# Loading the K/V down-projection weights as float32 with a casting DMA, in place of a bf16 copy made first

### What does this kernel compute?

```python
q  = (h @ Wq.T)                    # h = layernorm(x)
kc = (h @ Wk_down.T)               # 256 columns
vc = (h @ Wv_down.T)               # 256 columns
lat = concatenate([kc, vc], -1)    # per head; 512 columns: the stage that is changed
k, v = k_cmp @ Wk_up.T, v_cmp @ Wv_up.T      # the two halves of lat
x = x + layernorm(causal_attention(q, k, v) @ Wo.T)
x = x + layernorm(ffn(layernorm(x)))  # base_W, top-2 gate, lora_A, lora_B
```

### What does the change do?

The conversion of `WKVD4` into the DRAM copy `WKVDB` is left out, and the first stage loads `WKVD4` itself. The load is issued by GpSimd and casts float32 to bf16 on its way into SBUF; it no longer waits for a conversion. Every block loads the four groups anew, as before.

```diff
     conv_jobs = []
-    for i in range(4):
-        conv_jobs.append((sCVK, WKVDB[i], WKVD4[i]))
     for i in range(32):
         conv_jobs.append((sCVQ, WQB[i], WQ4[i]))
...
-    wkvdb_rd = sCVK.v + 4 * 16
...
         for cg in range(4):
             wp = cg % 2
-            W(SYN, (tS, wp_free[wp]), (sCVK, wkvdb_rd))
-            srcw = WKVDB[cg].rearrange("c p ch -> p c ch")
+            W(GPS, (tS, wp_free[wp]))
+            srcw = WKVD4[cg].rearrange("c p ch -> p c ch")
             dstw = WP[wp][:, 0:32 * 128].rearrange("p (c ch) -> p c ch", c=32, ch=128)
-            wm = sWPs[wp].inc(SYN.dma_start(out=dstw, in_=srcw), 16)
+            wm = sWPs[wp].inc(GPS.dma_start(out=dstw, in_=srcw), 16)
```

### What did one profiled run look like?

How to read it: one execution, slowest core, us unless ns; L and a number is a source line. 1 busy time by engine, 2 the same in 40 slices (tenths; PEclk the granted TensorE clock), 3 DMA queues, 4 the chain that set the end, 5 groups by cost and what they waited for, 6 DMA issues and landing times.

```text
span 5574.7 us, 37114 instructions; the slowest of 8 cores (5535.6 to 5574.7 us)
## 1 busy us (share of the span) xinstructions
PE 3020.1 (54%) x13056; PEld 1195.5 (21%) x13056; DVE 1527.4 (27%) x2250; ACT 1031.5 (19%) x977; POOL 86.1 (2%) x162
## 2 busy tenths in 40 slices
PE   0000000222222339798998288087999899895494
PEld 0000000000001114232334133033333233242242
DVE  0000000121221110266621401301666666503203
ACT  0000000011111110254500200100554454401101
POOL 4000000000000000000000000000000000000000
PEclk9999999966666669899999599599999999997697
DMA  9999999644444445400045155355000000163364
GB/s 121 111 110 111 109 121 111 125 143 142 129 136 143 132 139 151 106 1 1 16 112 146 44 153 142 139 144 146 21 1 1 1 1 1 22 169 83 88 170 136
DMA packets 542322, 540.37 MB, mean 97 GB/s; under 512 B 286512, under 2 KB 528176, under 8 KB 528704
## 3 DMA queue, kind: packets, MB, share of 16 engines
q1 hardware_dynamic: 524736, 411.68, 25.6%
q0 software_dynamic: 17408, 126.33, 19.5%
HBM read 579.76 MB, written 125.83 MB: 127 GB/s over the span
## 4 chain that ended last, share of the span: by engine, by line
PE 50%; another core or an unknown queue 14%; DMA 10%; DVE 8%; SPq 6%; ACT 6%; issue 3%; DVEq 2%; POOLq 0%; ACTq 0%; POOL 0%
PE psz L445 7%; SPq L218 6%; PE pss L480 5%; DVE BSTAT L194 5%; PE psa L739 4%; PE psb L354 4%; PE psb L739 4%; PE psa L568 4%; PE psb L568 4%; PE psa L354 4%; PE psb L452 3%; PE psa L452 3%; ACT UTM L210 3%; PE psa L291 2%
## 5 line engine op out<-in xcount | busy, mean ns | idle before, releaser
L291 PE MATMUL psa<-UFMA,WPa 128*128 128x512 bf16 x512 | 132.7, 425 | 1715.4 <-DMA WPa<-WKVDB 1713.8
L488 ACT ACTIVATE PTD<-pss 128x1024 bf16<-128x1024 f32 x768 | 741.9, 1023 | 662.8 <-PE pss L480 662.4
L494 DVE TENSOR_TENSOR PTD<-PTD,M 128x2048 bf16<-128x2048 bf16 x384 | 470.6, 1225 | 420.0 <-ACT PTD L488 420.0
L480 PE MATMUL pss<-QFM,KFM 128*128 128x512 bf16 x1536 | 403.8, 380 | 68.4 <-ACT PTD L488 45.5
L291 PEld LDWEIGHTS psa<-UFMA,WPa 128*128 128x128 bf16 x512 | 53.8, 107 | 1793.2 <-issue 1747.1
L194 DVE BATCH_NORM_STATS2 BSTAT<-XAb 128x6 f32<-128x512 f32 x160 | 96.9, 678 | 1118.6 <-DMA XAb<-X 1049.0
L206 ACT ACTIVATE STAT<-STAT 128x1 f32<-128x1 f32 x64 | 13.1, 204 | 2091.1 <-DVEq L204 2091.1
L445 PE MATMUL psz<-PTD,E 128*16 128x512 bf16 x1536 | 396.0, 380 | 0.2 <-DVE ACC L467 0.2
L354 PE MATMUL psa<-UFMA,WPa 128*128 128x512 bf16 x1024 | 231.3, 385 | 271.7 <-DMA WPa<-WQB 265.8
L739 PE MATMUL psa<-QFM,WPa 128*128 128x512 bf16 x1024 | 230.9, 384 | 28.0 <-DMA WPa<-BWBMB 28.0
L568 PE MATMUL psa<-QFM,WPa 128*128 128x512 bf16 x1024 | 229.8, 383 | 5.0 <-DVE QFM L518 2.2
(11 more groups left out here) (115 smaller groups left out, 2424.8 us busy)
## 6 DMA issues: line engine op xcount, KB each, us to landing
BWBMB<-BWBM POOLq DMA_DIRECT2D x32, 1088.0 KB, 793.8
XAa<-X SPq DMA_DIRECT2D x16, 2048.0 KB, 10.3
WQB<-WQ POOLq DMA_DIRECT2D x32, 1024.0 KB, 193.8
WOB<-WO POOLq DMA_DIRECT2D x32, 1024.0 KB, 485.3
XAb<-X SPq DMA_DIRECT2D x16, 2048.0 KB, 7.6
OUT<-OSTG SPq DMA_DIRECT2D x16, 1024.0 KB, 4.0
XAa<-XOWN SPq DMA_DIRECT2D x4, 2048.0 KB, 8.1
XAb<-XOWN SPq DMA_DIRECT2D x4, 2048.0 KB, 7.8
```

The costliest lines, as they stand in the source:

```text
L291: ins = TEN.matmul(PSab[pp][:], WP[wp][:, c * 128:(c + 1) * 128], ubuf[:, c * 512:(c + 1) * 512], start=(c == 0), stop=(c == 31))
L480: ins = TEN.matmul(PSS[:, kt * 512:(kt + 1) * 512], KFM[:, kv4 * 512 + kt * 128: kv4 * 512 + (kt + 1) * 128], QFM[:, h * 512:(h + 1) * 512 ...
L488: ins = SCA.activation(PTD[:, ptp * 2048 + hf2 * 1024: ptp * 2048 + (hf2 + 1) * 1024], PSS[:, hf2 * 1024:(hf2 + 1) * 1024], AF.Exp, scale= ...
L494: pm = vS.inc(VEC.tensor_tensor(PTD[:, ptp * 2048:(ptp + 1) * 2048], PTD[:, ptp * 2048:(ptp + 1) * 2048], M01[:], AL.mult))
```

### How long did it take before?

| what | value |
|---|---|
| time of the profiled execution | 5575.84 us |
| its span, slowest core (the eight: 5535.6 to 5574.7) | 5574.7 us |
| lowest timed run | 5572.98 us |
| PE busy with matmuls | 3020.1 us (54%) |
| DVE busy / ACT busy | 1527.4 / 1031.5 us |
| POOL busy | 86.1 us |
| idle time before the first-stage matmuls into `psa`, put down to their weights `WKVDB` | 1713.8 us |
| queue of GpSimd's DMA jobs (q0) | 126.33 MB, 17408 packets |
| queue of SyncE's DMA jobs (q1) | 411.68 MB, 524736 packets |

### What was predicted before the run?

Bound by DMA queues; the eighth block's load moves from 1925 us to 112 + 10 + 70 + 7 x 219 = 1725, 200 less, some 15 given back: 5390 us against 5575.84, range 5250 to 5530.

### Faster or slower?

New time over old: 0.9782, so faster.

The changed kernel takes 0.9782 of the time of the kernel before, 95% interval 0.9767 to 0.9798: with 5572 us before, that is 121 us less, where 186 us were predicted. The profiled execution of the changed kernel (span 5535.7 us) ran its later stages at a lower granted clock on some cores than the runs behind this ratio, so of its trace the first stage is compared, and the later stages only on core 3, which was not slowed.

What follows compares the result with a forecast made beforehand.

Steps and rivals of the forecast that it cites:

- That four conversions go, some 37 us: In the DMA queue: the change removes the four weight conversions, about 37 us of queue.
- That GpSimd standing still at the weight loads matters more: GpSimd's third and fourth weight loads wait for two matmul groups, cutting the flood into eight batches of twelve, 112 us each.
- That a transpose stands still until the batch has drained: SyncE's queue, first stage: transposes still stand still while a batch of twelve conversions drains, 112 us.
- That a block takes 219 us: First stage, one block: 112 batch + 10 weight loads + 10 held transpose and sharing + 70 three tiles + 17 two groups.
- the first matmuls come at 192: First block: its first groups start after 112 (batch) + 10 (weight loads) + 70 (three tiles) us.
- as forecast for two groups: Matmul groups within a block: two groups were counted at 17 us.
- 10 + 112 + 10 = 132: Within a block: 10 us weight loads ahead of the batch, 112 batch, 10 held transpose and sharing with the next loads.
- 74.2 us instead of 70: Within a block, after the held transpose: three further tiles were counted at 70 us.
- The 10 us for a direct load: First-stage weight loads: a direct float32 load takes about 10 us, estimated from 6.15 to 7.21 us for the bf16 load.
- That the last two groups give some 15 us back: End of the first stage: the last two groups wait for loads that can't be fetched ahead, losing some 15 us.
- That later stages stay the same: Stages after the first: no change in their time.
- The way to the other side: Direct load 25 us, cut into 512-byte pieces; blocks grow some 45 us, kernel about 5690 us; slower by over 2%: 0.08.

### Why was the prediction right, and where its size was off?

**The main cause.** The gain comes from holding the conversions back, not from loading the weights directly. The 96 to 100 large conversions keep the DMA engines at work for some 900 us in any order, and a DMA transpose of SyncE's queue makes little headway while they do. Issued all at once, they stood ahead of everything. In batches of twelve, each batch starts while matmul groups, statistics and normalisation of the next tile still run, which want little of the DMA engines; the time of that work is hidden, once per batch. With the wait put into the old kernel alone, copy and all, it took 0.9825 of the time (97 us less). With the direct load alone, all conversions issued first, it took 0.9935 (36 us less). Both together, the change, took 0.9782 (121 us less). One batch, four and eight, each with direct loads, ended the first stage at 2006, 1971 and 1929 us: about 11 us per added batch. With the copy, the seven added batches brought 107 us, some 15 each.

**Why the two halves do not add up.** Both together are worth 12 us less than the sum of 133 us, and in the first stage alone the gap is wider: it ended 38 us earlier with the direct load alone, 107 us with the batches alone and 116 us with both. With the batches in place, the direct load was thus worth 8 us there, and not 38. The traces show what takes the rest back. With the copy, GpSimd's queue holds nothing but conversions while a batch drains: the transpose was free again 113 to 121 us after the batch was issued, and the tile load behind it took 7.7 us. With direct loads, one weight load is issued just ahead of the batch and the next block's first two just behind it: the transpose was free after 131 to 137 us, and the tile load took 11.2 to 12.9 us. So although the batch of the change is issued 35 to 39 us ahead of the transpose and that of the kernel with the copy only 11 us, a batch brings less in it, 11 us against 15. That the weight loads are the cause is read from these two traces; no run shows it alone.

**That four conversions go, some 37 us:** right. The kernel with direct loads and an undivided flood was 36 us faster, and its block took 122.8 us, as before the change; the direct load itself neither brought nor cost anything there.

**That GpSimd standing still at the weight loads matters more:** right, and shown by the wait put in alone (97 us, against 36 for the direct load alone).

**That a transpose stands still until the batch has drained:** right. In the changed kernel the first transpose of each block was held about 95 to 108 us, the others took 4 us.

**That a block takes 219 us, and the first matmuls come at 192:** these two terms were too small. Measured were (1798.95 - 211.09) / 7 = 226.8 us and 211 us. The first block is 19 us late: the held transpose ended at 131 us instead of 122, and the tile loads behind it took 13.0, 10.1 and 10.0 us instead of 7.6. The block's two direct loads, which stand in the queue behind the batch, landed by 152 us and can have slowed only the first of these; in the kernel with the copy the same three loads took 10.4, 9.3 and 8.3 us, so the cause of the rest is open. The seven later blocks are 7.8 us longer each. From the first matmul to the issue of the fourth group's weights they took 17.0 us, as forecast for two groups (of the four groups of 32 matmuls that end a block); from there to the end of the held transpose 135.7 us, where the forecast had 10 + 112 + 10 = 132; and from there to the next block's first matmul 74.2 us instead of 70. The last 4 us lie in the first tile load after the hold, which took 11.2 to 12.9 us and the next ones some 7.5, while the next block's two direct loads were still landing. The 10 us for a direct load held where no conversions were issued behind it (10.0 and 12.0 us in a block of the kernel with the undivided flood); with a batch of twelve right behind it, it took 17.3 to 19.8 us. The sum is 19 + 7 x 7.8 = 74 us, which turns the forecast of 186 us into about 112, near the 121 measured.

**That the last two groups give some 15 us back:** about right. From the eighth block's first matmul to the first matmul of the query projection it took 123.3 us before and 136.8 us after, 13.5 us more. But I then read this 13.5 as a price of every direct load, and expected the undivided flood with direct loads to make the kernel slower by 1.3%; it became faster by 0.65%. By the traces, the price belongs to loads that compete with conversions, and to the query weights that were still to be fetched: with the undivided flood, which had drained long before, the last block took 130.5 us (1891.17 to 2021.65), 7.7 more than the blocks ahead of it.

**That later stages stay the same:** right, 3504.9 us before and 3500.6 us after on core 3, from the first load of query weights to the end.

**The way to the other side,** a direct load of 25 us in every block, did not happen; the slowest load that a group waited for took 19.8 us, and TensorE stood still for some 11 us per block before the third and fourth group.

What is argued from the traces and was not tried apart: why a weight load slows, from 11.1 to 18.9 us in the trace with batches of 24, when conversions are issued behind it in the same queue.

### What carries over to other kernels?

A flood of bulk transfers that nobody needs yet should not be issued all at once merely because its queue never blocks: a wait that lets it out in batches, each at a moment when the critical path is about to compute, hides some of it, here 11 to 15 us for each batch, without moving a byte less. When a change replaces one load by another on a different engine's queue, look at what that engine was about to issue: here the new place of the wait was worth more than twice the work that was saved. And take the cost of a unit from a stretch that holds nothing else; the last block of a stage is a poor sample.

### What did the runs show of the hardware?

How badly a long transfer holds a transpose. The DMA view of the kernel before, from 100 to 500 us, while a transpose and the conversions were under way together (packets, MB, share of 16 engines):

```profile
q0 software_dynamic: 2011, 43.88, 99.6%
q1 hardware_dynamic: 2011, 0.51, 0.8%
```

Both queues got exactly the same number of packets, but one of the conversions holds 21.8 KB (43.88 MB / 2011) and one of the transpose 254 bytes. The transpose thus got its share of turns and about 1% of the bytes. A transpose of 128 x 4096 bf16 elements is 1.05 MB, 4096 such packets, and at 2011 in 400 us would need 815 us; the trace has 762 us to its landing. The Trainium skill, page "DMA: Bandwidth & Descriptors", section "Queues, rings and completion order", says that each DMA engine goes round between the queues that have work, one packet at a time; the equal counts here agree with it. In a batch of the changed kernel (300 to 360 us), where direct loads stand in GpSimd's queue too, the counts are again near equal:

```profile
q0 software_dynamic: 706, 6.04, 91.6%
q1 hardware_dynamic: 716, 0.18, 7.2%
```

GpSimd's packets were smaller here, 8.6 KB on average (6.04 MB / 706), and the transpose got 716 in 60 us, 11.9 per us, against 5.0 per us before. So in these two windows a queue of small packets is delayed not by how much the other queue has to move, but by how large the other queue's packets are and how long it has any.
